# The first items of a fused transformer kernel reordered: keys' shifts on GpSimd, the last batch prepared later

## What was changed

GpSimd multiplies the reciprocal root with a negated mean (a new small tile that DVE writes), where DVE made that product; it does so right after the root. At the start, the latents' keys of batch 0 are transposed ahead of pair 0's weights; DVE makes the low queries of item 0 ahead of batch 2's statistics. In items 0 to 2 the queries' copy for the next item stands at the end of the item on ACT and DVE. Batch 3 is normalised in item 2, and its two parts are transposed in items 3 and 4, through bank 7, the projection's. Batches 1 and 2 keep banks 4 and 5. Pair 1's weights are transposed in item 2 (before: 3) and multiplied in item 6 (before: 5). The DMA transposes of the keys are issued behind items 1, 3 and 5.

```diff
-        KEYS_PS = (bank(5, 0, SQ), bank(4))
+        KEYS_PS = [(bank(5, 0, SQ), bank(4))] * (B - 1) + [(bank(7, 0, SQ), bank(7))]
...
         def pair_T_item(p):
-            return 3 if p == 1 else PAIR_ITEMS * (p - 1) + 1
+            return 2 if p == 1 else PAIR_ITEMS * (p - 1) + 1
         def pair_AB_item(p):
-            return 5 if p == 1 else PAIR_ITEMS * (p - 1) + 4
+            return 6 if p == 1 else PAIR_ITEMS * (p - 1) + 4
...  SyncE
             for n in range(ITEMS):
-                if n + 1 < B:
-                    keys_back(n + 1)
                 probs_T(n)
+                if n in (1, 3, 5):
+                    keys_back((n + 1) // 2)
...  GpSimd
             def keys_rstd(b, lo, hi, count):
                 pool.wait_ge(key_var_ready, count)
-                rsqrt(rstd[:, b * KT + lo:b * KT + hi], var_e[:, b * KT + lo:b * KT + hi], key_rstd_ready)
+                m = slice(b * KT + lo, b * KT + hi)
+                rsqrt(rstd[:, m], var_e[:, m], key_rstd_ready)
+                pool.wait_ge(key_rstd_ready, count)
+                pool.tensor_tensor(shift[:, m], minus_mean[:, m], rstd[:, m], ALU.mult).then_inc(key_shift_ready, 1)
...
             for n in range(ITEMS):
+                if n == 1:
+                    keys_rstd(B - 1, 0, KT, B + 1)
                 probs_low(n, 0)
-                if n + 1 < B:
-                    keys_low(n + 1)
+                if n < 2:
+                    keys_low(n + 1, 0)
+                    keys_low(n + 1, 1)
+                if n in (3, 4):
+                    keys_low(B - 1, n - 3)
                 probs_low(n, 1)
-                if n == 0:
-                    keys_rstd(B - 1, 0, KT, 2 * B)
...  ACT
             normalise_keys(0, 0, 1)
             normalise_keys(0, 1, 2)
+            act.wait_ge(ln_loaded, 64)
+            keys_T(0, 0)
             pair_T(0)
-            act.wait_ge(ln_loaded, 64)
-            keys_T(0)
+            keys_T(0, 1)
             pair_AB(0)
...
             for n in range(ITEMS):
-                if n == 1:
+                if n == 2:
                     for k in range(2):
                         normalise_keys(B - 1, k, B + 1)
-                if n + 1 < ITEMS:
+                if LAG <= n < ITEMS - 1:
                     queries_high(n + 1)
                 exponentials(n, 0)
                 if n in pairs_AB:
                     pair_AB(pairs_AB[n])
                 probs_high(n, 0)
-                if n in pairs_T:
+                if n < 2:
+                    keys_T(n + 1, 0)
+                    keys_T(n + 1, 1)
+                if n >= LAG and n in pairs_T:
                     pair_T(pairs_T[n])
+                if n in (3, 4):
+                    keys_T(B - 1, n - 3)
                 if n >= LAG:
                     attended_high(n - LAG)
                 exponentials(n, 1)
-                if n + 1 < B:
-                    keys_T(n + 1)
                 probs_high(n, 1)
+                if n < LAG:
+                    queries_high(n + 1)
+                    if n in pairs_T:
+                        pair_T(pairs_T[n])
...  DVE
             key_stats(0, split=True)
-            key_shift(0, CT, KT, 1)
-            key_shift(0, 0, CT, 2)
             key_stats(1)
-            key_shift(1, 0, KT, 3)
-            keys_high(0, low=True)
+            keys_high(0, 0, low=True)
+            keys_high(0, 1, low=True)
             pair_AB_low(0)
+            queries_low(0)
             key_stats(2)
-            key_shift(2, 0, KT, 4)
-            queries_low(0)
             for n in range(ITEMS):
                 maximum(n, 0)
-                if n == 1:
-                    key_shift(B - 1, 0, KT, B + 1)
-                if n + 1 < ITEMS:
+                if LAG <= n < ITEMS - 1:
                     queries_low(n + 1)
                 if n in pairs_AB:
                     pair_AB_low(pairs_AB[n])
                 maximum(n, 1)
-                if n + 1 < B:
-                    keys_high(n + 1)
+                if n < 2:
+                    keys_high(n + 1, 0)
+                    keys_high(n + 1, 1)
+                if n < LAG:
+                    queries_low(n + 1)
                 if n == 0:
                     key_stats(B - 1)
+                if n in (3, 4):
+                    keys_high(B - 1, n - 3)
...  PE
-                    if b:
-                        pe.wait_ge(keysT_copied, 2 * b - 1 + k)
+                if b == B - 1:
+                    pe.wait_ge((pair_wT_copied, keysT_copied)[k], (2, 2 * b + 1)[k])
+                elif b:
+                    pe.wait_ge(keysT_copied, 2 * b - 1 + k)
...  attend(n, half), for n < 2
-                        pe.wait_ge(keysT_copied, 2 * B)
+                        pe.wait_ge(keysT_copied, 2 * B - 2)
...  project(n), for n == 0
-                    pe.wait_ge(pair_wT_copied, 2)
+                    pe.wait_ge(keysT_copied, 2 * B)
...
+            keys_T(0, 0)
             pair_T(0)
+            keys_T(0, 1)
             pair_AB(0, 0)
             pair_AB(0, 1)
-            keys_T(0)
             queries(0)
             for n in range(ITEMS):
                 scores(n, 0)
                 if n < LAG:
                     scores(n, 1)
-                    if n != 1:
-                        queries(n + 1)
-                    keys_T(n + 1)
-                    if n == 1:
-                        queries(n + 1)
+                    queries(n + 1)
+                    if n < 2:
+                        keys_T(n + 1, 0)
+                        keys_T(n + 1, 1)
+                    if n in pairs_T:
+                        pe.wait_ge(pair_ab_low_ready, 1)
+                        pair_T(pairs_T[n])
                     continue
...
                 if n in pairs_AB:
                     pair_AB(pairs_AB[n], 1)
+                if n in (3, 4):
+                    keys_T(B - 1, n - 3)
                 scores(n, 1)
```

More of the change, by code:

```diff
@@ L83, in transformer_program @@
         var_e = sb("var_e", [P, B * KT])
+        minus_mean = sb("minus_mean", [P, B * KT])
         shift = sb("shift", [P, B * KT])
@@ L363, in keys_rstd, with keys_low @@
                 pool.wait_ge(key_var_ready, count)
-                rsqrt(rstd[:, b * KT + lo:b * KT + hi], var_e[:, b * KT + lo:b * KT + hi], key_rstd_ready)
[L366 to L370, removed]
+                m = slice(b * KT + lo, b * KT + hi)
+                rsqrt(rstd[:, m], var_e[:, m], key_rstd_ready)
+                pool.wait_ge(key_rstd_ready, count)
+                pool.tensor_tensor(shift[:, m], minus_mean[:, m], rstd[:, m], ALU.mult).then_inc(key_shift_ready, 1)
+            def keys_low(b, k):
+                lo, hi = KEY_PARTS[k]
+                pool.wait_ge(keysT_high_ready, 2 * b + k + 1)
+                pool.tensor_tensor(ktl[:, b, lo:hi], early[:, b * NK + lo:b * NK + hi], kth[:, b, lo:hi],
+                                   ALU.subtract).then_inc(keysT_low_ready, 1)
             keys_rstd(0, CT, KT, 1)
             keys_rstd(0, 0, CT, 2)
-            keys_rstd(1, 0, KT, 4)
-            keys_rstd(2, 0, KT, 6)
+            keys_rstd(1, 0, KT, 3)
+            keys_rstd(2, 0, KT, 4)
             for n in range(ITEMS):
+                if n == 1:
+                    keys_rstd(B - 1, 0, KT, B + 1)
                 probs_low(n, 0)
-                if n + 1 < B:
-                    keys_low(n + 1)
+                if n < 2:
[3 more added lines that the diff above has]
+                    keys_low(B - 1, n - 3)
                 probs_low(n, 1)
-                if n == 0:
-                    keys_rstd(B - 1, 0, KT, 2 * B)
             def rsqrt_half(c, src_sem, count, dst_sem, dst=rstd, src=var_e):
@@ L444, in pair_AB, with keys_T @@
                 nc.scalar.copy(ab[:, p % 2, :, 0::2, :], AB_PS).then_inc(pair_ab_high_ready, 1)
[L446 to L452, removed]
+            def keys_T(b, k):
+                lo, hi = KEY_PARTS[k]
+                act.wait_ge(keysT_made, 2 * b + k + 1)
+                g = 2 - 2 * k
+                nc.scalar.activation(early[:, b * NK + lo:b * NK + hi], KEYS_PS[b][k], ACT.Identity,
+                                     bias=ln_cols[:, g + 1:g + 2], scale=ln_cols[:, g:g + 1]).then_inc(keysT_copied, 1)
             def normalise_keys(b, k, count):
@@ L715, in latents, with minus_means @@
                         stats_of(x_cur[:, QT * b + j, :], b * KT + CT + j)
+                def minus_means(part):
+                    step(nc.vector.tensor_scalar(minus_mean[:, part], mv[:, part, 0], -1.0, None, ALU.mult))
                 def latents_variance():
@@ L734, in key_stats @@
                     settle()
+                    minus_means(lat)
+                    settle()
                     latents_variance().then_inc(key_var_ready, 1)
@@ L737, in key_stats, with keys_high @@
                 settle()
-                aggregate(tok if split else slice(tok.start, lat.stop))
+                part = tok if split else slice(tok.start, lat.stop)
+                aggregate(part)
```

(30 more changed lines are left out.)

## The program it belongs to

```python
def _L0_xattn_ref(x, latents, ln_m_g, ln_m_b, ln_l_g, ln_l_b, Wq, Wkv, Wout):
    heads, dim_head = (16, 64)
    scale = dim_head ** (-0.5)
    x = layer_norm(x, ln_m_g, ln_m_b)          # context, 4 x 512 x 128
    lat = layer_norm(latents, ln_l_g, ln_l_b)  # latents, 4 x 256 x 128
    q = lat @ Wq
    kv_input = jnp.concatenate([x, lat], axis=1)
    k, v = jnp.split(kv_input @ Wkv, 2, axis=-1)
    q, k, v = (split_heads(q), split_heads(k), split_heads(v))
    attn = jax.nn.softmax(jnp.einsum('bhid,bhjd->bhij', q, k) * scale, axis=-1)
    out = jnp.einsum('bhij,bhjd->bhid', attn, v)
    return out.transpose(0, 2, 1, 3).reshape(b, m, heads * dim_head) @ Wout

x = x + _L0_xattn_ref(ctx_1024, _layernorm(x), ...)
```

## Baseline

| what | value |
| --- | --- |
| time, median of 3 runs (lowest to highest) | 539.69 us (538.38 to 540.36) |
| the profiled execution: its time, its span | 538.91 us, 537.1 us |
| busy share of the span: PE, DVE, ACT, GpSimd | 92%, 73%, 71%, 46% |
| PE busy from 10 to 20, 20 to 30, 30 to 40, 40 to 50 us | 3.60, 8.27, 2.95, 7.72 us |
| granted TensorE clock in these four stretches (1 is full) | 0.55, 0.77, 0.57, 0.91 |
| an item's exponential, cast, maximum: mean of one (two each in an item) | 904, 832, 952 ns |

### Its profile

The page is one execution under the profiler, slowest core; times in us unless marked ns, Lnnn a source line. Parts: engine busy times, 40 slices in busy tenths (PEclk is TensorE's granted clock), DMA queues, the critical chain, the costliest instruction groups (busy, mean ns, idle before and its releaser), DMA issues.

```text
span 537.1 us, 11796 instructions
## 1 busy us (share of the span) xinstructions
PE 492.9 (92%) x4149; PEld 373.6 (70%) x4149; DVE 391.6 (73%) x1028; ACT 383.8 (71%) x748; POOL 249.6 (46%) x187
## 2 busy tenths in 40 slices
PE   6548989999999999999999999899899699999993
PEld 6326767777777777777777777795568576777763
DVE  4456657676766776776766776568878779999998
ACT  4568869898898898998998998735644644455561
POOL 3158656676676766676776776612710200000002
PEclk9569999999999999999999999998999989999998
DMA  7447899999979788896878999900000201111001
GB/s 201 102 89 172 146 234 226 207 241 227 193 180 161 156 170 163 129 197 152 170 171 156 167 209 184 201 1 1 2 1 1 79 1 40 41 41 39 1 2 39
DMA packets 225846, 65.73 MB, mean 122 GB/s; under 512 B 208656, under 2 KB 223360, under 8 KB 225792
## 3 DMA queue, kind: packets, MB, share of 16 engines
q1 hardware_dynamic: 223888, 64.37, 59.4%
q10 hardware_dynamic: 1904, 0.66, 0.5%
HBM read 12.58 MB, written 0.52 MB: 24 GB/s over the span
## 4 chain that ended last, share of the span: by engine, by line
PE 62%; DVE 10%; ACT 3%; issue 3%; POOL 2%; DMA 1%; DVEq 0%; ACTq 0%; POOLq 0%
PE ps L1195 16%; PE ps L1213 6%; PE ps L1215 6%; PE ps L1214 6%; PE ps L1125 3%; PE ps L1478 2%; PE ps L1480 2%; PE ps L1479 2%; PE ps L1463 2%; PE ps L1465 2%; PE ps L1464 2%; DMA ptT<-phl 1%; ACT probs L473 1%; PE ps L1279 1%; PE ps L1233 1%
## 5 line engine op out<-in xcount | busy, mean ns | idle before, releaser
L360 POOL TENSOR_TENSOR phl<-probs,phl 128x768 f16<-128x768 f32 x128 | 210.4, 1644 | 108.5 <-ACT phl L481 108.5
L774 DVE TENSOR_REDUCE neg_max<-ps 128x1 f32<-128x768 f32 x128 | 121.9, 952 | 41.3 <-PE ps L1195 41.0
L473 ACT ACTIVATE probs<-ps,neg_max 128x768 f32<-128x768 f32 x128 | 115.7, 904 | 6.7 <-DVE neg_max L774 1.9
L1195 PE MATMUL ps<-kv,qkh 128*128 128x512 f16 (+1 forms) x512 | 106.8, 332 | 12.8 <-ACT probs L473 9.6
L481 ACT CAST phl<-probs 128x768 f16<-128x768 f32 x128 | 106.5, 832 | 8.7 <-DMA ptT<-phl 5.0
L1213 PE MATMUL ps<-ptT,kv 128*128 128x256 f16 x384 | 104.7, 273 | 4.7 <-issue 1.9
L1215 PE MATMUL ps<-ptT,kv 128*128 128x256 f16 x384 | 104.7, 273 | 0.0
L1214 PE MATMUL ps<-ptT,kv 128*128 128x256 f16 x384 | 104.7, 273 | 0.0
L355 POOL TENSOR_TENSOR rstd<-var_e,minus_half 128x4 f32<-128x4 f32 (+2 forms) x14 | 14.4, 1029 | 158.0 <-DVE var_e L706 146.7
L1195 PEld LDWEIGHTS ps<-kv,qkh 128*128 128x128 f16 x512 | 47.3, 99 | 34.5 <-ACT qkh L467 8.2
L1195 PE MATMUL ps<-kv,qkl 128*128 128x512 f16 (+1 forms) x256 | 63.9, 332 | 0.0
(11 more groups left out here) (184 smaller groups left out, 942.7 us busy)
## 6 DMA issues: line engine op xcount, KB each, us to landing
ptT<-phl SPq DMA_TRANSPOSE x128, 3.5
w_in_sb<-in_L_ffn_w_in SPq DMA_DIRECT2D x8, 256.0 KB, 3.5
mid<-in_L_ffn_w_out SPq DMA_DIRECT2D x8, 256.0 KB, 3.1
w1n<-in_L_ffn_w SPq DMA_DIRECT2D x8, 256.0 KB, 2.7
w2n<-in_L_ffn_w SPq DMA_DIRECT2D x8, 256.0 KB, 2.9
w<-in_L_xattn_Wkv SPq DMA_DIRECT2D x1, 896.0 KB, 6.5
ctx_sb<-in_ctx SPq DMA_DIRECT2D x3, 256.0 KB, 6.6
w<-in_L_xattn_Wq SPq DMA_DIRECT2D x1, 448.0 KB, 3.3
```

Of the source, the lines that this page charges most:

```text
L360: pool.tensor_tensor(lo, probs[:, j, :], hi, ALU.subtract).then_inc(probs_low_ready, 1)
L473: nc.scalar.activation(probs[:, j, :], S_PS[j][:, 0:NK], ACT.Exp, bias=neg_max[:, j:j + 1], accum_out=den[:, 2 * (n % 8) + j, :]).then_inc ...
L774: nc.vector.tensor_reduce(neg_max[:, j:j + 1], S_PS[j][:, 0:NK], op=ALU.max, axis=AX.X, negate=True).then_inc(max_ready, 1)
L1195: last = mm(S_PS[j][:, lo:hi], w[:, n % 2, q], keys[:, b, lo:hi], start=start, stop=w is qkl, skip_group_check=True)
```

## Forecast, written ahead of the run

PE was taken to bound the steady items (busy 189.2 of 190 us), with the change acting in the front's chain through DVE, ACT, PE and GpSimd. Net 2.6 - 2.1 + 0.7, about 1 us slower: 540.7 us, range 537.5 to 544.

## Timing with the edit

| | kernel before | changed kernel |
| --- | --- | --- |
| median of 6 runs each | 538.82 us | 543.24 us (541.21 to 543.73) |
| the profiled execution: its time, its span | 538.91, 537.1 us | 543.58, 541.8 us |

The account below looks back on a forecast made before the run.

Parts of the forecast that it names:

- the sum: Whole kernel: item 3's scores 2.6 us late, 2.1 given back, 0.7 added for batch 3's transposes; about 1 us slower.
- The first exponential: Item 0 on ACT: low queries about 2 us forward, GpSimd's work 0.9 back; from 24.04 to 22.95.
- The chain: Items 0 to 2, ACT, DVE, PE: 8.6 us between successive items' exponentials; item 3's scores at 45.7 to 46.1, 2.6 late.
- What item 3 gives back: From item 3: 1.4 us of keys' copies wait with 0.3 of issue, 0.4 of pair 1's transposes; 2.1 in all.
- the wait for the keys' copies: Attention's wait at item 3, the first with attended values: 1.4 us, with 0.3 of issue, comes back.
- the other stalls only move: Pair 1's products and the transfers under the expert loads: stalls shift in time; no term for them in the net.
- The clock: PE's scores in the front's chain: 1.15 us, or 2.1 at the half clock.
- The other side: PE at full clock in items 1 to 3, chain two to four us shorter: 536.5 us; faster by over 0.5%: 0.13.
- the removed wait of 7.98 us: PE's wait ahead of item 2 in the kernel before, 7.98 us, which the change was to remove.

## Afterwards

### Why the prediction was right in direction and short in size

The main cause of the loss is the place of the queries' copies. With them at the end of items 0 to 2, on ACT and DVE, scores, maximum and exponentials of neighbouring items no longer overlap: 8.7 us pass from one item's first exponential to the next, and PE idles 11.7 us ahead of the scores of items 1 to 3, for 9.6 before the change. With the copies alone put back ahead of the exponentials, the changed kernel took 538.86 us, where it had taken 543.24; the kernel before takes 538.3 to 538.8. PE's idle time fell by 5.3 us by that, its busy time by 0.8.

I forecast 540.7 us, within 537.5 to 544, and gave slower by over 0.5% a chance of 0.20, within 0.5% 0.67. It came to 543.24 and 0.82% slower. The range held it and the direction was right, but the likeliest case was not: of the 4.4 us the sum had 1.0.

- The first exponential. I had it behind batch 2's normalisation and came, with low queries earlier by 2 us less 0.9 given back for GpSimd's products, to 22.95. Measured 22.97, but by luck. The normalisation ended at 21.10 in the kernel before; what held the exponential there until 24.04 was the copy of item 1's queries ahead of it, which waited for PE:

```profile
23.75 0.38 ACT L467 ACTIVATE qkh<-ps 128x256 f16<-128x256 f32 x1 [2.66 <-PE ps L1181]
```

In the changed kernel PE made these queries 2.2 us earlier, and the exponential then did stand behind the normalisation, which came 2.0 us later (20.65, was 18.68): ahead of batch 2's statistics DVE now waited 2.20 us for the queries' high copy and wrote the low one. The shift on GpSimd neither gains nor loses: it starts 1.40 us after the start of the root (19.02 and 20.42), and DVE's product started 1.36 after it before.
- The chain. The sum had 8.6 us from one exponential to the next, and item 3 at 45.7 to 46.1. The trace has 8.67 and 8.68, and item 3 at 44.94. Item 1's exponential came at 31.64 where I had 33.0. My own terms (22.95, 8.6, and 1.0 for batch 3's statistics) add up to 32.6 only, and the 1.0 was not there: the statistics ended at 30.62, just as the scores did, and the maximum began at 30.65. The items behind kept that lead.
- What item 3 gives back. I had 2.1 us from the wait for the keys' copies and pair 1's transposes; item 3 took 4.46 where it took 6.14 before, 1.7 less. Item 4, with batch 3's second part, cost 1.1 more (0.7 in my sum for both parts): beside the transposes, PE waited 0.50 us there with the first projection for ACT to copy the keys out of the projection's bank, which I had not priced. At item 7 the changed kernel is 1.09 us late, and my sum had 1.2. That it fits is luck too: item 3 started 1.0 less late than I had (1.65 us for 2.6), and items 3 and 4 together gave back 0.8 less (0.6 for 1.4).
- That the other stalls only move is the step that failed. The transposes of the keys are DMAs in the same queue as the probabilities' transposes and all loads, and that of batch 3 moved behind eleven small loads, where the queue had no room. With that move alone in the kernel before it took 540.82 us against 538.26, 1.8 us by the ratio, and PE waited 3.24 us for item 6's transposes (1.06 without the move). With the small loads moved away, the kernel before and the changed one both took 14.24 us over items 7 to 10, instead of 17.26 and 19.50. I had read the queue's stalls as the loads' alone and did not ask what was being added to a full queue.
- The clock was a term of the sum for the scores of items 1 and 2 (2.1 us for 1.15), and they did run at half. It is also one of item 3, in some executions: in the second trace of the changed kernel item 3 ran at half clock and took 7.30 us, 2.84 more than in the first. With idle transposes of PE in items 0 to 2 the kernel took 541.33 us, beside 545.17 for the changed kernel on the same chip. The kernel before and two variants of it reached item 3 at full clock in their traces; of the changed kernel's two traces and those of its three variants, four of five began it at half.
- The other side, that PE keeps its clock and the removed wait of 7.98 us shows, did not happen. The wait was removed and its time spent in the new chain. With the copies put back the gain was there for a while, 2.66 us ahead of the kernel before at item 7 (62.33 against 64.99); items 7 to 10 with the queue of transposes took 1.96 of them (19.22 against 17.26), and the kernel's time was that of before (ratio 1.0004).

What stays open. The parts do not add up to one number: 1.8 us for the DMAs alone, 4.2 by the ratios for the place of the copies, and a total of 4.4 or, on another chip, 6.4. The first two exceed 4.4, so the rest of the change should gain; the 2.66 us at item 7 with the copies put back say so too, but no run has that rest alone. At item 7 the changed kernel was 1.1 us late in one trace and 4.4 in another (66.08, 69.34 against 64.99). Which of the two copies matters, ACT's or DVE's, was not tested. How often item 3 runs at half clock is known from these few traces alone, since one execution of each kernel is profiled. And 1.2 of the 4.7 us between the first two spans lie behind the attention stage (192.7 against 191.5), where nothing was changed: there PE was busy for 174.2 us against 172.9 with the same 1575 matmuls, at a granted clock of 0.96 against 0.97. The other traces have 190.9 to 192.2 there, and no run here tells what sets it.

### What to carry to other kernels

When an instruction is moved to the end of an item, add up the round trip from one item to the next through all engines and look for what no longer overlaps: removing a wait of 8 us gained nothing, because three items then paid 2.4 to 5.8 us each. A DMA has two prices, its own time and its place in its queue; before it is moved, look at what stands ahead of it there and who waits for what stands behind. And where PE idles for a few microseconds before a busy stretch, count that stretch at both clocks.

### What the runs showed of the hardware

The clock at the start of a busy stretch was not the same in two executions of one kernel: 1.00 over 46 to 50 us after 2.45 us of idling, 0.50 after 3.26. The idle time just ahead does not tell it alone: with the queries' copies put back, item 3's scores ran at the half clock after 1.04 us of idling, behind scores that had run at the half clock too. That PE has these two levels and falls to the lower one when idle is also what the Trainium skill says, page "TensorE: Matmul & The Clock Gate", section "What's actually happening"; the granted clocks of 1.00 and 0.50 agree with these levels. With 44 idle transposes more, the kernel took 541.33 us beside 545.17.

A small cast on DVE took almost five times as long beside GpSimd. Timeline, changed kernel:

```profile
11.71 0.28 DVE L772 CAST kv<-early 128x256 f16<-128x256 f32 x1
```

```profile
49.04 1.64 POOL L361 TENSOR_TENSOR phl<-probs,phl 128x768 f16<-128x768 f32 x1 [3.22 <-ACT phl L488]
```

```profile
49.49 1.34 DVE L772 CAST kv<-early 128x256 f16<-128x256 f32 x1
```

The cast took 0.28 us alone and 1.34 us when it began under a subtraction of GpSimd; that one ended at 50.68, the cast at 50.83. The first such cast of item 1 did the same: it began at 33.99 under a subtraction that ended at 35.21, and ended at 35.36, after 1.37 us. The Trainium skill, page "SBUF — State Buffer", section "Who interferes with whom", says that DVE's second port pair is shared with GpSimd under an exclusive lock; two casts that end 0.15 us after GpSimd's instruction agree. Batch 3's casts moved under such subtractions by the change (1.34 and 1.29 us, at 49.49 and 54.63), but no wait of PE in items 3 and 4 is put down to them.
